# A perceiver step: the first work of each self-attention layer issued from the last tile of the cross-attention layer before it

## The chip, the cores and the metric

The kernel runs on one core of a Trainium2 chip. Its engines have queues of their own and meet through semaphores: TensorE (PE) multiplies and transposes, VectorE (DVE) and ScalarE (ACT) read its PSUM banks, GpSimd (POOL) works in SBUF, SyncE (SP) issues most transfers. The metric is the device time of the core in microseconds, the median of several runs.

## The reference

Six stages on x (32 sequences x 64 tokens x 256), each of the form `x = x + stage(layernorm(x))`:

```python
x = x + _L0_xattn_ref(_layernorm(x), ctx_1024, ctx_1024, ...)   # cross attention, 32 x 256 keys, 16 heads of 16
x = x + _L0_attn_ref(_layernorm(x), ...)     # self attention over 64 tokens, plus a second layernorm of its input
x = x + _L0_ffn_ref(_layernorm(x), ...)      # 8 experts, the top 2 of each token
x = x + _L1_xattn_ref(_layernorm(x), ctx_1024, ctx_1024, src_mask, pad_mask, ...)   # cross attention with masks
x = x + _L1_attn_ref(_layernorm(x), ...)     # self attention, causal
x = x + _L1_ffn_ref(_layernorm(x), ...)      # 8 experts, each picks its 256 tokens
```

All of it is float32. An attention is: query, key and value projections of the normed rows, scores by head, softmax, product with the values, output projection, residual.

## The kernel before

x stays in SBUF as 16 tiles (NT) of 128 tokens; a tile holds BT = 2 sequences. The six stages run one after the other, and each stage has one function for each engine (`cross_tensor`, `self_tensor`, `cross_scalar` and so on), in which the order of that engine's queue is written out by hand. Nothing schedules at run time: an engine issues its instructions in the order of the text, and a `wait_ge` holds up all that stands behind it in that queue.

**Cross layers** (lines 187 to 668; layer 1 is unmasked, layer 2 masked). A tile has two batches, b = 2t and 2t + 1. For each of them TensorE makes the key (`key`, L215) and two halves of the value (`value`, L224), the scores of 16 heads (`scores`, L237), turns the exponentials (`turns`, 16 transposes, L251) and multiplies them with V (`product`, L265 and, with the scale rows that POOL made, L272). `output` (L279) of a tile is issued in the tile after it. VectorE takes the maxima (L454, or L463 and L469 with masks), adds V's bias (L474), copies two of the four turned banks (`first_turns`, L480), scales the context (L488, L489) and adds the output to x, after which it takes the statistics of the finished rows (L76 to L79) for the next layer's norm. ScalarE takes the exponentials (L372), evicts key and query (L358, L351) and copies the other two turned banks (`second_turns`, L380). POOL scales (L595), spreads queries (L587) and masks.

**Self layers** (lines 683 to 1054). A tile: transpose the normed rows y (L689), copy them to SBUF (`yT`, L830), query and key in one bank (`query_key`, 16 matmuls of 128 columns, L698), eviction with bias (L835, L839), V in the same bank (L707, evicted by VectorE at L925 or L927), spread by POOL (L1018), scores (L724), maxima (L909, in the causal layer after L905), 16 exponentials (L852), turns, product, output. `transpose_y` and `query_key` run two tiles ahead of the scores.

**Norms.** `rstd_gpsimd` (L91) is a power of -0.5 on POOL over columns of the statistics, one column for a tile; `y_vector` (L101) on VectorE waits for it and writes y. The first self layer also adds a second norm of its input: `norm_scales` (L996 to L998, with one more power) and `bias` (L1006 to L1010, four operations for a tile) on POOL. VectorE's `norm(t)` waits for `bias(t - 2)` there, since it overwrites the y that `bias` reads.

**The hand-over from a cross layer to the self layer behind it**, as it was:

- VectorE's `start_vector` (L105, called at L560, after the last `reciprocal`) makes y of tiles 0 and 1, and for that waits for POOL's roots of two tiles, which POOL issues behind its last scaling (L1037). `first_turns(31)` stands behind it.
- TensorE does `turns(31)`, `product(31)`, `output(15)`, and then opens the self layer: `transpose_y(0)`, `transpose_y(1)`, `query_key(0)`, `value(0)`, `query_key(1)`, and tile 0 with `scores(0)` (L799 to L807).
- POOL does `spread(0)`, the roots of the other 14 tiles, which need the statistics of the last tile, then `norm_scales`, `bias(0)`, `bias(1)`.
- VectorE opens with `norm(2)`, which needs the 14 roots and, in the first layer, `bias(0)`; behind it stands the copy of V of tile 0 (L963, L964). `query_key(1)` waits for that copy, since V lies in the bank that it writes.

Of the kernel before, what the change touches and what calls it, by code (L numbers as in the profile page):

```python
# [12 lines left out]
P = 128  # L13
# [53 lines left out]

NORM = ["chain", "stats_chain", "rstd_ready", "y_ready"]
# [35 lines left out]

def start_vector(nc, dve, m, L):  # L105

    for t in range(L.first_norms):
        y_vector(nc, dve, m, m.y[:, t, :], t, L)
# [78 lines left out]
def cross_tensor(nc, pe, m, L, s):  # L187
# [95 lines left out]
    def tile(t, odd, first=False, last=False):  # L283
# [17 lines left out]
        scores(b + 1, odd, 1, first)  # L301
        if not last:
            key(t + 1, 1 - odd, 0)
# [4 lines left out]
        value(b + 1, odd, 1, 0)  # L308
        turns(b, 0, b + 1)
# [30 lines left out]
def cross_scalar(nc, act, m, L, s):  # L340
# [42 lines left out]
    def tile(t, first=False, last=False):  # L383
# [12 lines left out]
        if L.masked:  # L396
            exps(b, 0, range(2, PG))
        exps(b + 1, 1, range(2 if L.masked else PG))
        if not last:
            key(b + 2, 0)  # L400
# [19 lines left out]
def cross_vector(nc, dve, m, L, s, following, before_last=None):  # L420
# [81 lines left out]
    def tile(t, odd, first=False, last=False, last_but_one=False):  # L502
# [5 lines left out]
        if another and not L.masked:  # L508
            norm_stats(t + 2)
        if not (first and L.early):  # L510
# [56 lines left out]
def cross_gpsimd(nc, pool, m, L, s):  # L567
# [53 lines left out]
    def tile(t, first=False, last_but_one=False, last=False):  # L621
# [21 lines left out]
        if another:  # L643
            bias(t + 2)
    if L.early:
# [37 lines left out]
def self_tensor(nc, pe, m, L, s, following, router):  # L683
    n = L.first

    def transpose_y(t, odd):
        pe.wait_ge(m.norm.y_ready, L.ys + t + 1)
        for d in range(DC):
            last = nc.tensor.transpose(m.bank[YO][:, d * P:(d + 1) * P], m.y[:, odd, d * P:(d + 1) * P],  # L689
# [21 lines left out]
    def scores(t, odd, first=False):  # L711
# [7 lines left out]
        for g in range(DC):  # L719
            for c in range(BT):  # L720
                for j in range(PG):
# [4 lines left out]
                    if g == DC - 1 and c == BT - 1:  # L726
                        last.then_inc(s.scores_in_psum, 1)

# [1422 lines left out]
```

## Time and profile before

| | |
|---|---|
| median of 3 runs | 1238.31 us (1237.68 to 1241.76) |
| the profiled execution | 1236.71 us |
| its span, first to last instruction | 1234.9 us |
| mean granted TensorE clock | 0.925 of full speed (2.4 GHz) |
| busy: PE, PEld, DVE, ACT, POOL | 1089.3, 933.1, 785.6, 701.4, 437.7 us |
| first cross layer ends, first self layer begins | about 298 to 327 us |
| second cross layer ends, second self layer begins | about 873 to 894 us |

The profile gives each instruction its engine, line, start and duration. Busy time is summed by engine; PE's includes overlapped ends of pipelined matmuls. The chain of waits goes back from the last instruction of the span, at each step to what released it; "issue" in it is time for which the profile shows no releaser. The windows view gives busy time by engine in a chosen stretch, with the granted clock.

### The profile page before, as it was taken

What the parts mean: (1) busy time and instruction counts of PE and PEld (TensorE: products, weight loads), DVE (VectorE), ACT (ScalarE), POOL (GpSimd) and SP (SyncE); (2) the same over time, 40 slices, a digit from 0 to 9 for tenths busy, and PEclk for the clock granted to TensorE, in tenths of its full rate; (3) what the DMA queues carried; (4) which work ended last, traced back from release to release, by engine and by line L of the source; (5) the groups of instructions that cost most, each with busy time, mean ns of one, the idle gap of its engine ahead of it and who ended that gap; (6) DMA issues with size and microseconds to landing.
All of it is one profiled execution on the core that took longest, in us unless ns stands there. A gap on an engine that the chain in (4) does not pass through costs nothing.

```text
span 1234.9 us, 41450 instructions
## 1 busy us (share of the span) xinstructions
PE 1089.3 (88%) x15438; PEld 933.1 (76%) x15438; DVE 785.6 (64%) x2677; ACT 701.4 (57%) x2794; POOL 437.7 (35%) x554
## 2 busy tenths in 40 slices
PE   6999999998599974998899999999789988169996
PEld 4888888886588863897688888888587877148885
DVE  5777767675266656464789898887457774764211
ACT  4666766674499851232567676767389983012231
POOL 2122222210666620543555555553223330012332
PEclk9999999999799985899799999999889996569998
DMA  5441010101000010443222222234000004014551
GB/s 190 155 185 45 25 34 25 34 17 37 1 3 2 2 49 22 115 132 106 73 83 64 85 68 83 62 85 163 2 2 3 0 2 137 3 27 159 170 175 18
DMA packets 49732, 81.67 MB, mean 66 GB/s; under 512 B 7504, under 2 KB 39408, under 8 KB 46704
## 3 DMA queue, kind: packets, MB, share of 16 engines
q1 hardware_dynamic: 43168, 66.94, 16.2%
q0 software_dynamic: 6480, 13.57, 5.0%
q8 instruction: 57, 0.93, 0.3%
q14 instruction: 27, 0.22, 0.1%
HBM read 66.86 MB, written 13.63 MB: 65 GB/s over the span
## 4 chain that ended last, share of the span: by engine, by line
PE 75%; DVE 10%; ACT 6%; issue 5%; POOL 2%; DMA 1%; DVEq 0%; POOLq 0%; ACTq 0%
PE aux L215 9%; PE scores L251 9%; PE aux L224 9%; PE scores L237 6%; PE aux L265 5%; PE aux L1658 5%; PE scores L1669 4%; ACT sb_probs L852 4%; PE aux L1254 3%; PE aux L206 3%; PE scores L1264 3%; PE aux L698 3%; PE aux L279 2%; PE aux L756 2%; DVE sb_shifted L905 2%
## 5 line engine op out<-in xcount | busy, mean ns | idle before, releaser
L372 ACT ACTIVATE sb_probs<-scores,sb_neg_max 128x256 f32<-128x256 f32 x256 | 117.8, 489 | 94.2 <-DVE sb_neg_max L454 94.2
L372 ACT ACTIVATE sb_probs<-sb_probs,sb_neg_max 128x256 f32<-128x256 f32 x256 | 126.9, 504 | 55.5 <-DVE sb_neg_max L469 55.5
L224 PE MATMUL aux<-sb_proj,sb_ctx_slots 128*128 128x256 f32 x512 | 132.1, 381 | 0.5 <-DVE sb_V L474 0.5
L215 PE MATMUL aux<-sb_ctx_slots,sb_proj 128*128 128x256 f32 x512 | 127.7, 393 | 0.0
L251 PE MATMUL scores<-sb_shapes,sb_probs 128*128 128x128 f32 x1024 | 124.4, 273 | 2.4 <-ACT sb_probs L372 2.4
L251 PEld LDWEIGHTS scores<-sb_shapes,sb_probs 128*128 128x128 f32 x1024 | 115.3, 140 | 11.6 <-ACT sb_probs L372 5.2
L595 POOL TENSOR_TENSOR sb_inv_rows<-sb_inv_sum,sb_shapes 128x256 f32<-128x256 f32 x64 | 39.4, 616 | 204.7 <-DVE sb_inv_sum L494 204.7
L215 PEld LDWEIGHTS aux<-sb_ctx_slots,sb_proj 128*128 128x128 f32 x512 | 94.5, 194 | 21.7 <-issue 10.9
L224 PEld LDWEIGHTS aux<-sb_proj,sb_ctx_slots 128*128 128x128 f32 x512 | 90.6, 191 | 9.8 <-DVE sb_V L474 1.1
L463 DVE CUSTOM_DVE_ANT_0 sb_probs<-scores,sb_add_mask 128x256 f32<-128x256 f32 x256 | 93.7, 419 | 5.3 <-issue 5.3
L454 DVE TENSOR_REDUCE sb_neg_max<-scores 128x2 f32<-128x512 f32 x128 | 79.5, 684 | 21.0 <-PE scores L237 21.0
L852 ACT ACTIVATE sb_probs<-sb_shifted,sb_neg_tile_max 128x64 f32<-128x64 f32 x256 | 85.1, 334 | 2.8 <-DVE sb_neg_tile_max L909 1.1
L698 PE MATMUL aux<-sb_yT,sb_proj 128*128 128x128 f32 x512 | 72.2, 298 | 15.7 <-DVE sb_V L925 10.3
L480 DVE COPY sb_pT<-scores 128x512 f32<-128x512 f32 x128 | 82.2, 683 | 0.4
L698 PEld LDWEIGHTS aux<-sb_yT,sb_proj 128*128 128x128 f32 x512 | 65.8, 208 | 20.1 <-DVE sb_V L925 11.1
L237 PE MATMUL scores<-sb_K,sb_qbd 32*128 32x256 f32 x1024 | 75.5, 408 | 5.0 <-issue 2.5
L265 PEld LDWEIGHTS aux<-sb_pT,sb_V 128*32 128x32 f32 x4096 | 60.2, 110 | 25.3 <-issue 20.2
L1025 POOL TENSOR_TENSOR sb_inv_rows<-sb_tile_inv,sb_shapes 128x512 f32<-128x512 f32 x32 | 33.6, 1049 | 128.7 <-DVE sb_tile_inv L914 128.7
L1714 ACT ACTIVATE sb_yT_all<-aux,sb_cols 128x256 f32<-128x256 f32 x64 | 30.4, 475 | 81.7 <-PE aux L1658 81.7
L380 ACT ACTIVATE sb_pT<-scores 128x512 f32<-128x512 f32 x128 | 70.3, 610 | 11.4 <-PE scores L251 11.2
L474 DVE TENSOR_TENSOR sb_V<-aux,sb_rows 128x256 f32<-128x256 f32 x128 | 53.6, 419 | 35.9 <-PE aux L224 35.0
L852 ACT ACTIVATE sb_probs<-scores,sb_neg_tile_max 128x64 f32<-128x64 f32 x256 | 76.0, 358 | 0.0
(235 smaller groups left out, 2555.0 us busy)
## 6 DMA issues: line engine op xcount, KB each, us to landing
sb_ctx_slots<-in_ctxT SPq DMA_DIRECT2D x64, 256.0 KB, 3.4
sb_w<-in_mix_w SPq DMA_DIRECT2D x16, 1024.0 KB, 7.0
sb_keep_drop<-mask_rows SPq DMA_DIRECT2D x32, 256.0 KB, 3.6
o_rows<-sb_pT SPq DMA_DIRECT2D x39, 128.0 KB, 2.3
sb_w<-in_mix_w SPq DMA_DIRECT2D x2, 2048.0 KB, 8.5
sb_proj<-in_proj SPq DMA_DIRECT2D x3, 1024.0 KB, 5.1
y_rows<-sb_y SPq DMA_DIRECT2D x16, 128.0 KB, 1.7
y_rows<-sb_z SPq DMA_DIRECT2D x16, 128.0 KB, 1.7
```

The lines of the kernel that those rows point to most:

```text
L215: last = nc.tensor.matmul(m.ring[0][:, g * S2:(g + 1) * S2], L.wk[:, d, g * P:(g + 1) * P], m.ctxT[:, slot, d, :], start=d == 0, stop=d == ...
L224: last = nc.tensor.matmul(m.ring[1][:, k * D:(k + 1) * D], m.ctxT[:, slot, d, k * P:(k + 1) * P], L.wv[:, d, :], start=d == 0, stop=d == D ...
L237: last = nc.tensor.matmul(m.scores[:, j * 512 + g * S2:j * 512 + (g + 1) * S2], m.qbd[rows, odd, c, g, :], m.K[rows, c, g, :], start=True, ...
L251: last = nc.tensor.transpose(m.scores[:, r * 512 + n * P:r * 512 + (n + 1) * P], m.probs[:, c, 2 * r + j, k * P:(k + 1) * P], m.ident[:, :])
L265: nc.tensor.matmul(m.context[32 * j:32 * j + 32, g * S:(g + 1) * S], m.V[:, c, k, head_columns(p, a)], m.pT[:, p // 2, p % 2, k, a * S:(a ...
L372: last = nc.scalar.activation(m.probs[:, c, p, :], source, ACT.Exp, bias=m.neg_max[:, c, 2 * j + g:2 * j + g + 1], accum_out=m.row_sum[:, ...
L380: nc.scalar.activation(m.pT[:, r, :, :, :], m.scores[:, r * 512:(r + 1) * 512], ACT.Identity).then_inc(s.pT_second_ready, 1)
L454: nc.vector.tensor_reduce(m.neg_max[:, c, 2 * j:2 * j + 2], bank, AX_X, ALU.max, negate=True).then_inc(s.max_ready, 1)
L463: nc.vector.tensor_tensor_reduce(out=m.probs[:, c, g * PG + j, :], in0=m.scores[:, j * 512 + g * S2:j * 512 + (g + 1) * S2], in1=m.add_mas ...
L480: nc.vector.tensor_copy(m.pT[:, r, :, :, :], m.scores[:, r * 512:(r + 1) * 512]).then_inc(s.pT_first_ready, 1)
L698: last = nc.tensor.matmul(m.bank[QK][:, at + g * P:at + (g + 1) * P], weight[:, d, g * P:(g + 1) * P], m.yT[:, odd, d, :], start=d == 0, s ...
L852: last = nc.scalar.activation(m.probs[:, odd, p, c * S:(c + 1) * S], source, ACT.Exp, bias=m.neg_tile_max[:, odd, k:k + 1], accum_out=m.ti ...
```

## The change

Each self layer's functions are cut in two. A set of parts (`self_parts_*`) is shared, and a small set of steps (`self_start_*`) is handed to the cross layer's function as `start`, which issues them from its last tile or right behind it. The self layer's function then begins without them. The roots are split anew: columns 0 to 12 (`EARLY = NT - 3`) are taken by POOL at the end of cross tile 14, columns 13 to 15 within the self layer's tile 0; `norm_scales` is split in the same way. The first two tiles' transposes go to two halves of bank QK, which is the cross layer's key bank, and no longer one after the other to bank YO. The counts that the `z_chain` semaphore waits for, and a few arguments, are adapted. The core of the diff:

```diff
+EARLY = NT - 3
 def y_vector(nc, dve, m, y, t, L):
-        dve.wait_ge(m.norm.rstd_ready, L.rstd_at if isinstance(t, int) and t < 2 else L.rstd_rest)
+        dve.wait_ge(m.norm.rstd_ready, L.rstd_at if isinstance(t, int) and t < EARLY else L.rstd_rest)
-def start_vector(nc, dve, m, L):
...
 def cross_tensor(nc, pe, m, L, s, start):    # in tile(t, odd, first, last)
         scores(b + 1, odd, 1, first)
+        if last:
+            start.transpose_y(0)
+            start.transpose_y(1)
         if not last:
             key(t + 1, 1 - odd, 0)
         if not first:
             output(t - 1)
         value(b + 1, odd, 1, 0)
+        if last:
+            start.query_key(0)
         turns(b, 0, b + 1)
         value(b + 1, odd, 1, 1)
         product(b, 0, first)
...
     tile(NT - 1, 1, last=True)
+    start.value(0)
     turns(B - 1, 1)
+    start.query_key(1)
     pe.wait_ge(s.v_ready, (L.done * B + B) * KT)
     product(B - 1, 1)
+    start.scores()
     pe.wait_ge(s.x_done, L.done * NT + NT - 1)
     output(NT - 1)
...
 def cross_scalar(nc, act, m, L, s, start):
+        if last:
+            if not L.masked:
+                exps(b + 1, 1, range(1))
+            start.yT(0)
+            start.yT(1)
+            exps(b + 1, 1, range(0 if L.masked else 1, PG))
+            second_turns(b)
+            act.wait_ge(s.qbd_ready, (L.done * NT + NT) * BT)
+            start.query_key(0)
+            return
         exps(b + 1, 1, range(2 if L.masked else PG))
...
 def cross_vector(nc, dve, m, L, s, start, before_last=None):
             norm_stats(t + 2)
+        if last:
+            dve.wait_ge(s.yT_in_psum, L.done * NT + NT)
+            start.y(0)
+            start.y(1)
         if not (first and L.early):
             value(b, 0, 0)
...
     reciprocal(B - 1, 1)
-    dve.wait_ge(s.yT_in_psum, L.done * NT + NT)
-    start_vector(nc, dve, m, following)
+    start.value()
     first_turns(B - 1)
+    start.norm()
     context(B - 1, 1)
+    start.maxima()
     output(NT - 1)
...
 def cross_gpsimd(nc, pool, m, L, s, start):
             drop_keys(b + 1, 1)
+        if last:
+            start.norm_scales()
+            start.bias(0)
+            start.bias(1)
...
+        if last_but_one:
+            start.rstd()
...
+def self_start_tensor(nc, pe, m, L, s):
+    part = self_parts_tensor(nc, pe, m, L, s)
+    def query_key(t):
+        if t == 0:
+            pe.wait_ge(s.yT_ready, L.first + 2)
+        else:
+            pe.wait_ge(s.v_ready, L.first + 1)
+        if t == 0:
+            pe.wait_ge(L.weights_loaded, 16)
+        part.query_key(t, t)
+    return Named(transpose_y=lambda t: part.transpose_y(t, t, m.bank[QK][:, t * D:(t + 1) * D]), query_key=query_key,
+                 value=lambda t: part.value(t, t), scores=lambda: part.scores(0, 0, True))
+def self_start_scalar(nc, act, m, L, s):
+    def yT(t):
+        act.wait_ge(s.yT_in_psum, L.first + 2)
+        part.yT(t, t, m.bank[QK][:, t * D:(t + 1) * D])
+    return Named(yT=yT, query_key=lambda t: part.query_key(t, t))
+def self_start_vector(nc, dve, m, L, s):
+    return Named(y=lambda t: y_vector(nc, dve, m, m.y[:, t, :], t, L), value=lambda: part.value(0, 0),
+                 norm=lambda: part.norm(2, 0), maxima=lambda: part.maxima(0, 0))
+def self_start_gpsimd(nc, pool, m, L, s):
+    def norm_scales():
+        part.norm_scales(False)
+        if L.normed:
+            pool.wait_ge(m.consts_ready, 3)
+    return Named(rstd=lambda: rstd_gpsimd(nc, pool, m, L.stats_before, 0, EARLY), norm_scales=norm_scales,
+                 bias=lambda t: part.bias(t, t))
...
 def self_tensor(nc, pe, m, L, s, following, router):    # in tile(t, slot, stage)
-        if stage != "end":
-            scores(t, odd, stage == 0)
+        if stage not in (0, "end"):
+            scores(t, odd)
...
-    transpose_y(0, 0)
-    pe.wait_ge(s.yT_ready, n + 1)
-    transpose_y(1, 1)
-    pe.wait_ge(L.weights_loaded, 16)
-    query_key(0, 0)
-    value(0, 0)
-    pe.wait_ge(s.v_ready, n + 1)
-    query_key(1, 1)
     tile(0, 0, 0)
...
 def self_gpsimd(nc, pool, m, L, s, following):
-    rstd_gpsimd(nc, pool, m, L.stats_before, 0, 2)
     spread(0, 0)
-    rstd_gpsimd(nc, pool, m, L.stats_before, 2, NT)
-    if L.normed:
-        pool.wait_ge(m.norm.rstd_ready, L.rstd_rest)
-        norm_scales()
-        pool.wait_ge(m.consts_ready, 3)
-    bias(0, 0)
-    bias(1, 1)
     tile(0, 0, 0)
+    rstd_gpsimd(nc, pool, m, L.stats_before, EARLY, NT)
+    norm_scales(True)
     tile(1, 1)
```

`self_scalar` loses its opening `yT(0)`, `yT(1)`, `query_key(0)`, and `self_vector` its opening `norm(2)`, `value(0)` and the maxima of tile 0.

## Rows read from the trace of the kernel before

**Rows 1.** Windows view: stretch: length, busy us (instructions) of PE, PEld, DVE, ACT, POOL, clock, DMA.

```profile
298.00:326.80 28.80, 13.98 (x181) 12.29 (x178) 6.04 (x19) 4.50 (x13) 15.39 (x19) 0.76 0.13 37
320.70:324.50 3.80, 3.77 (x20) 3.55 (x20) 0.00 (x0) 0.00 (x0) 1.75 (x3) 0.50 0.00 0
340.00:420.00 80.00, 79.42 (x1702) 70.05 (x1702) 51.56 (x146) 72.81 (x402) 52.94 (x75) 1.00 0.01 2
873.00:893.90 20.90, 13.21 (x162) 11.57 (x162) 5.97 (x19) 4.13 (x13) 7.01 (x8) 0.79 0.00 2
```

**Rows 2.** Chain of waits, first hand-over: start us, us, what.

```profile
289.63 1.11 PE scores L237 x16
...
291.44 3.77 ACT sb_probs L372 x16
...
310.42 2.56 POOL sb_rstd L91
...
318.90 0.73 POOL sb_x L1010
...
320.73 3.78 PE aux L698 x16
...
326.44 0.38 ACT sb_yT L830
...
326.83 4.86 ACT sb_probs L852 x32
...
335.51 4.75 ACT sb_probs L852 x32
```

**Rows 3.** Chain of waits, second hand-over and the tiles behind it.

```profile
863.03 1.20 PE scores L237 x16
...
882.90 2.56 POOL sb_rstd L91
...
892.43 0.74 DVE sb_shifted L905
...
893.91 5.42 ACT sb_probs L852 x32
...
900.36 0.75 DVE sb_shifted L905
...
910.15 0.75 DVE sb_shifted L905
...
918.36 0.75 DVE sb_shifted L905
```

**Rows 4.** Chain of waits: TensorE's groups at full clock, and two neighbouring self tiles.

```profile
340.39 1.12 PE scores L724 x32
...
353.41 1.98 PE aux L698 x16
...
360.88 1.98 PE aux L698 x16
...
838.95 0.37 PE aux L199 x2
...
858.30 0.86 PE aux L224 x4
859.16 1.75 PE scores L251 x16
...
861.78 1.03 PE aux L265 x64
862.81 0.22 PE aux L272 x16
```

**Rows 5.** Line L101 by its durations (ns: least, median, most); timeline of POOL and of DVE.

```profile
L101 DVE TENSOR_SCALAR sb_y<-sb_x,sb_moments,sb_rstd x64: 401/412/814, 8.1 to 999.4; 128x256 f32 x40, 128x256 f32<-128x256 f32 x24
...
284.98 0.62 POOL L595 TENSOR_TENSOR sb_inv_rows<-sb_inv_sum,sb_shapes 128x256 f32<-128x256 f32 x1 [9.05 <-DVE sb_inv_sum L494]
...
860.09 1.28 DVE L480 COPY sb_pT<-scores 128x512 f32<-128x512 f32 x2
```

More of the change, by code:

```diff
@@ L397, in tile @@
             exps(b, 0, range(2, PG))
+        if last:
[8 more added lines that the diff above has]
+            return
         exps(b + 1, 1, range(2 if L.masked else PG))
-        if not last:
-            key(b + 2, 0)
+        key(b + 2, 0)
         second_turns(b)
@@ L727, in scores, with self_tensor @@
                         last.then_inc(s.scores_in_psum, 1)
+    return Named(transpose_y=transpose_y, query_key=query_key, value=value, scores=scores)
+def self_start_tensor(nc, pe, m, L, s):
[10 more added lines that the diff above has]
+                 value=lambda t: part.value(t, t), scores=lambda: part.scores(0, 0, True))
+def self_tensor(nc, pe, m, L, s, following, router):
+    n = L.first
+    part = self_parts_tensor(nc, pe, m, L, s)
+    transpose_y, query_key, value, scores = part.transpose_y, part.query_key, part.value, part.scores
     def turns(t, odd):
@@ L869, in tile @@
         exps(t, odd)
-    yT(0, 0)
-    yT(1, 1)
-    query_key(0, 0)
     tile(0, 0, 0)
@@ L910, in maxima, with value, self_vector, stats @@
                                     source, AX_X, ALU.max, negate=True).then_inc(s.max_ready, 1)
+    def value(t, slot):
+        dve.wait_ge(s.v_in_psum, n + t + 1)
+        V, values = heads_apart(m.V[:, slot // 2, slot % 2, :]), heads(m.bank[QK][:, 0:D])
+        if L.bv_row is None:
+            nc.vector.tensor_copy(V, values).then_inc(s.v_ready, 1)
+        else:
+            nc.vector.tensor_tensor(V, values, heads(L.bv_row), ALU.add).then_inc(s.v_ready, 1)
+    return Named(norm=norm, maxima=maxima, value=value)
+def self_start_vector(nc, dve, m, L, s):
+    part = self_parts_vector(nc, dve, m, L, s)
+    return Named(y=lambda t: y_vector(nc, dve, m, m.y[:, t, :], t, L), value=lambda: part.value(0, 0),
+                 norm=lambda: part.norm(2, 0), maxima=lambda: part.maxima(0, 0))
+def self_vector(nc, dve, m, L, s, following):
+    n = L.first
+    part = self_parts_vector(nc, dve, m, L, s)
+    norm, maxima, value = part.norm, part.maxima, part.value
+    def stats(t):
+        dve.wait_ge(s.x_done, t + 1)
+        tile_stats_vector(nc, dve, m, L.stats + t, t)
     def reciprocal(t, odd):
@@ L961, in tile @@
             norm(t + 3, 1 - odd)
-    norm(2, 0)
-    value(0, 0)
     tile(0, 0, 0)
@@ L987, in self_vector, with self_parts_gpsimd, norm_scales @@
     stats(NT - 1)
-def self_gpsimd(nc, pool, m, L, s, following):
+def self_parts_gpsimd(nc, pool, m, L, s):
     n = L.first
-    def norm_scales():
-        link = Link(pool, s.z_chain, 0)
-        link(nc.gpsimd.tensor_tensor(m.z_scale[:, :], m.rstd[:, :], m.rstd[:, :], ALU.mult))
-        link(nc.gpsimd.tensor_scalar(m.z_scale[:, :], m.z_scale[:, :], -EPS, 1.0 + EPS, ALU.mult, ALU.add))
-        link(nc.gpsimd.tensor_tensor(m.z_scale[:, :], m.z_scale[:, :], bc(m.minus_half[:, :], [P, NT]), ALU.pow))
+    def norm_scales(rest):
+        if not L.normed:
+            return
+        first, end, before = (EARLY, NT, 3 + 3 * 3) if rest else (0, EARLY, 0)
+        pool.wait_ge(m.norm.rstd_ready, L.rstd_rest if rest else L.rstd_at)
+        link = Link(pool, s.z_chain, before)
+        scale, rstd = m.z_scale[:, first:end], m.rstd[:, first:end]
+        link(nc.gpsimd.tensor_tensor(scale, rstd, rstd, ALU.mult))
+        link(nc.gpsimd.tensor_scalar(scale, scale, -EPS, 1.0 + EPS, ALU.mult, ALU.add))
+        link(nc.gpsimd.tensor_tensor(scale, scale, bc(m.minus_half[:, :], [P, end - first]), ALU.pow))
     def bias(t, odd):
@@ L1021, in spread, with self_gpsimd @@
                                     ALU.mult).then_inc(s.qbd_ready, 1)
+    return Named(norm_scales=norm_scales, bias=bias, spread=spread)
+def self_start_gpsimd(nc, pool, m, L, s):
+    part = self_parts_gpsimd(nc, pool, m, L, s)
+    def norm_scales():
[4 more added lines that the diff above has]
+                 bias=lambda t: part.bias(t, t))
+def self_gpsimd(nc, pool, m, L, s, following):
+    n = L.first
+    part = self_parts_gpsimd(nc, pool, m, L, s)
+    norm_scales, bias, spread = part.norm_scales, part.bias, part.spread
     def scale(t):
```

65 lines of the change are left out of this document (30 added, 35 removed).

## The prediction

> **What bounds it now.** I read the windows view first. Between the last cross-attention matmuls and the first exponentials of the self layer, TensorE is busy 13.98 of 28.80 us at the first hand-over and 13.21 of 20.90 us at the second, where in the middle of the first self layer it is busy 79.42 of 80 us [rows 1]. So the two hand-overs are holes in the engine that bounds its neighbours, and the chain of waits says what fills them.
>
> At the first one [rows 2] the last scores of the cross layer end at 289.63 + 1.11 = 290.74. Then everything of the self layer is still to come: POOL's reciprocal roots (2.56 us) for fourteen tiles, `norm_scales`, which holds a root over as many columns again, the four operations of `bias(0)` (0.73 us for the last, ending at 319.63). Only then can VectorE do `norm(2)`, and in its queue the V copy stands behind that, and TensorE's `query_key(1)` (320.73, 3.78 us) behind the copy. The first exponential starts at 326.83. At the second hand-over [rows 3] the scores end at 863.03 + 1.20 = 864.23, the same roots (2.56 us) stand in the chain, but no `norm_scales`; the first exponential starts at 893.91. From scores to exponential it is 36.09 us and 29.68 us.
>
> The clock matters too: `query_key` takes 1.98 us in the middle of the layer [rows 4] and 3.78 us after the hole [rows 2], where the granted clock is 0.50, that is 1.2 GHz [rows 1].
>
> **The change, part by part.** No arithmetic is added or removed except a split of the roots (13 and 3 columns in place of 2 and 14) and of `norm_scales` (13 and 3 in place of 16). No DMA is moved; SP's queue stays as it is. What changes is the order on four queues.
>
> *TensorE.* Behind the last cross scores come now, in its order: two transposed tiles, `output(14)`, `value(31,0)`, `query_key(0)`, `turns(30)`, `value(31,1)`, `product(30)`, the self layer's `value(0)`, `turns(31)`, `query_key(1)`, `product(31)`, the self scores, `output(15)`, then the transposes of tile 2. Prices at full clock [rows 4]: a pair of transposes 0.37; four 256-column matmuls (value or output) 0.86; `turns` 1.75; `product` 1.03 + 0.22 = 1.25; `query_key` 1.98; self scores 1.12. The sum: 3 x 0.37 (transposes) + 5 x 0.86 (three values, two outputs) + 2 x 1.75 + 2 x 1.25 + 2 x 1.98 + 1.12 = 1.11 + 4.30 + 3.50 + 2.50 + 3.96 + 1.12 = 16.49. To this ScalarE's eviction of tile 2's transposes, 0.38 [rows 2], and three hand-offs between engines that I put at 0.2 together (in the chain the exponential follows this eviction directly). That makes 17.1 us from the last cross scores to the first self exponential, if TensorE never waits.
>
> *Does it wait?* ScalarE: the eight exponentials and their reads of the last batch (3.77 us from 291.44 [rows 2]) get two transposes' evictions among them, 2 x 0.38, and so end near 296.0 in the first layer. TensorE gets to the end of `turns(30)` at 290.74 + 0.74 + 0.86 + 0.86 + 1.98 + 1.75 = 296.9, so they hide. Behind them ScalarE copies two banks and evicts query and key; four evictions of 128 columns cost at most the 0.38 of one with 256 each, so 1.5 us, and TensorE has `value(31,1)` and `product(30)`, 2.1 us, in that time. The two sides meet within some tenths: bounds 0 to 1 us a layer, I take 0. VectorE: the V copy of tile 0 hides behind `turns(31)`; the copies of that turn hide behind `query_key(1)`, 1.98 us; `norm(2)` is needed only by the last transposes. POOL: the roots of 13 columns start when its tile 14 is done, and `norm_scales` and two `bias` now stand behind the scaling that ended at 284.98 + 0.62 = 285.6 [rows 5]: about 0.5 + 2.6 + 2 x 3.0 us (an estimate from the root and four operations of 0.73 us each [rows 2]), so to 294.7, and ahead of the next scaling, which `product(30)` needs by 298.8. Hidden by some 4 us less the scaling's 0.62; if that cover were gone, `product(30)` would be late by what is missing. The other three roots go past the queue's `spread(0)`, `spread(1)` and `bias(2)`, and must be ready only for tile 13: nothing.
>
> *What the cross tile loses.* The two norms now stand in VectorE's queue ahead of `first_turns(29)`. A norm costs 0.41 us, at most 0.81 [rows 5], a pair 0.82 to 1.63. In the masked layer the copies of `first_turns(29)` took 1.28 us from 860.09 [rows 5], to 861.37, and `product(29)` started at 861.78 [rows 4]: 0.41 us of slack, so 0.4 to 1.2 us reach the chain; I take 0.4, as VectorE's neighbour POOL is waiting there. In the first layer ScalarE's own copies end later, and I take 0 (bounds 0 and 0.8).
>
> Here a rule of the skill speaks. The slowest norm took 0.81 us where the median took 0.41 [rows 5]. The Trainium skill, "SBUF — State Buffer", section "SBUF: two separate sides", says VectorE and GpSimd share one pair of ports under an exclusive lock, the later one blocked for the other's whole instruction. By that rule both norms could stand behind POOL's work, which is the upper end above, and the sum would be some 1.6 us later in all; the spread of the norm's durations agrees with it.
>
> *First layer*: 290.74 + 17.1 = 307.8 against 326.83: 19.0 us. *Second layer*: 864.23 + 0.4 + 17.1 = 881.7 against 893.91: 12.2 us; its masked maxima take 0.74 us and a reduction, and end before the eviction of tile 2 does.
>
> *What is late next.* The first tile's exponentials are as long as before (4.86 and 5.42 us), and TensorE again waits during them. Exponential to exponential the first layer took 335.51 - 326.83 = 8.68 us against 360.88 - 353.41 = 7.47 in the middle [rows 2, 4]; the second, from maxima to maxima, took 900.36 - 892.43 = 7.93, then 9.79, against 8.21 [rows 3]. With TensorE warm it would get back up to 1.2 and 1.3 us. But POOL and VectorE now do `output(15)`, its statistics and the V copy of tile 1 after the first maxima, ahead of `query_key(2)`: in the second layer that can cost up to 1.8 us (a `query_key` at 3.78 in place of 1.98). Bounds -1.8 to +2.5 in all; I take +0.9, by the two rows of the middle.
>
> **Sum**: 19.0 + 12.2 + 0.9 = 32.1 us. The profiled execution took 1236.71 us (span 1234.9), so 1204.6; the median of the three runs stands 1.6 us above it, so **1206 us**.
>
> **Rivals.**
>
> *Low clock stays longer.* TensorE sits at 1.2 GHz through the moved block's two `query_key` (2 x 1.8 a layer) and two more tiles (1.2 to 1.6 each by the periods above): 7.2 + 5.6 = 12.8, some of which lies in the time before already, so about 10 us worse: 1216. For it: clock 0.50 behind the hole [rows 1]. Against: the block has no gap, and 16 transposes in a row took 1.75 us in the last cross tile [rows 4]. 0.12. The Trainium skill, "TensorE: Matmul & The Clock Gate", section "Part 4: PE-mode transpose", says that the full clock does not engage for PE's transposes; by that rule a block with 38 transposes would take this rival's time. The trace speaks against it: those transposes ran at 0.11 us each, and the matmul groups between them at full speed.
>
> *A queue blocks in the last cross tile.* ScalarE's eviction of query and key stands behind two turns, V behind it on VectorE, `query_key(1)` behind V, `product(31)` behind that: if one is 3 us late in each layer, 1212. For it: the margins above are tenths; against: every step has one. 0.06.
>
> *It does not reach the end*: something behind the self layers, a weight load say, sets the time, and the gain turns into idle time there: 1238. Against: the chain of waits passes through both self layers and behind them through TensorE's matmuls. 0.03.
>
> *Slower*: TensorE is busy 79.42 of 80 us in the first self layer [rows 1]. If the new rhythm of the first tiles left it at 1.2 GHz, each tile there would take up to 7.47 us more; from 32.1 / 7.47 = 4.3 such tiles on the gain is gone, and eight would give 1206 + 60 = 1266. Against: before, the layer left the slow clock in its second tile, and the exponentials take their 4.8 us either way. 0.02.
>
> **Numbers.** My forecast has 0.77, its own range 1201 to 1211 from the bounds above (down by 1.6 for the first tiles and some 3 where I took each step at its longest, up by 2.7, 1.2 and 1 for the tiles, the norms and the key's eviction). With the blocked queue 0.83 lies in 1200 to 1214; the rest is left out. A measurement tells some 0.3% (3.7 us) from no change. Faster: 0.77 + 0.12 + 0.06 = 0.95; the same 0.03; slower 0.02.
>
> **What would show it.** Right: the first exponential some 17 us behind the last cross scores, a TensorE with no wait over 0.5 us in between, `query_key` under 2 us both times, roots of 13 columns in tile 14. Wrong: a wait of TensorE for ScalarE's key eviction or VectorE's V in the last cross tile; granted clock 0.50 ahead of the first exponential; the gap coming back behind tile 1, or behind the self layers as idle time of another engine.

## The result and the profile after

The median of four runs went from 1237.99 us (1234.50 to 1241.76) to 1201.01 us (1200.19 to 1203.37), a ratio of 0.9704 with a 95% interval of 0.9672 to 0.9736: 37.0 us faster. The same two kernels in a later series of runs gave 1234.34 us (9 runs) and 1201.97 us (5 runs), a ratio of 0.9731 (0.9718 to 0.9745): 32.4 us. The forecast was 32.1 us and 1206 us.

First the windows of the changed kernel that answer to [rows 1], in the same columns: the stretch between the last cross scores and the first exponential, at both hand-overs, and the 8.7 us behind the second.

```profile
290.10:306.80 16.70, 16.65 (x285) 14.98 (x286) 10.48 (x27) 8.90 (x31) 9.33 (x15) 1.00 0.20 65
840.70:857.20 16.50, 16.43 (x285) 15.07 (x286) 11.14 (x47) 9.18 (x31) 4.25 (x7) 1.00 0.01 2
857.30:866.00 8.70, 6.36 (x62) 5.77 (x61) 4.27 (x14) 7.20 (x39) 3.42 (x5) 0.80 0.00 1
```

The holes are gone: TensorE is busy 16.65 of 16.70 and 16.43 of 16.50 us, at clock 1.00. Behind the second one the clock falls to 0.80, which it did not do where the block itself runs.

The chain of waits of the changed kernel (start, us, what), which answers to [rows 2] and [rows 3]:

```profile
288.99 1.11 PE scores L233 x16
...
292.43 2.05 PE aux L723 x16
...
301.15 1.79 PE aux L723 x16
...
306.31 0.23 PE aux L714 x2
...
306.56 0.38 ACT sb_yT L873
306.94 4.75 ACT sb_probs L914 x32
314.39 4.75 ACT sb_probs L914 x31
...
842.96 1.78 PE aux L723 x16
...
851.53 1.79 PE aux L723 x16
...
857.32 5.30 ACT sb_probs L914 x32
```

Roots, `norm_scales` and biases no longer stand in the chain. At the first hand-over it goes from the last scores through short steps of VectorE (maxima) and ScalarE (exponentials and evictions) to `query_key(0)` at 292.43, and from there through TensorE's matmuls to ScalarE's last eviction; at the second it passes through TensorE's matmuls from the last scores to that eviction. `query_key` (L723) takes 2.05 and 1.79 us where the second one took 3.78. The first exponential comes at 306.94 instead of 326.83.

Where all the time went, by stretches. A row is one profiled execution; the stretches are worked out from the timeline's starts and ends: the end of the last cross scores, the first and the last exponential of a self layer, the first scores of the second cross layer. (The timeline's ends of matmuls lie up to 0.13 us off the chain's, so 36.12 and 29.81 here are the 36.09 and 29.68 of the prediction.)

| profiled execution | start to last cross scores | hand-over 1 | self layer 1 | to the 2nd cross layer's scores | 2nd cross layer | hand-over 2 | self layer 2 |
|---|---|---|---|---|---|---|---|
| before | 290.71 | 36.12 | 118.87 | 147.62 | 270.78 | 29.81 | 129.13 |
| before, again | 290.85 | 36.24 | 118.40 | 144.72 | 268.80 | 31.14 | 129.52 |
| after | 290.07 | 16.77 | 117.63 | 146.56 | 269.62 | 16.56 | 130.16 |
| after, again | 290.87 | 16.78 | 117.83 | 144.70 | 269.51 | 16.57 | 131.59 |
| first layer alone | 290.15 | 16.77 | 117.41 | 146.20 | 268.63 | 29.81 | 129.07 |
| second layer alone | 290.89 | 37.89 | 118.38 | 146.83 | 269.63 | 16.57 | 130.93 |
| POOL's part alone | 290.55 | 23.31 | 118.71 | 146.56 | 268.95 | 23.16 | 127.64 |
| the order alone | 290.57 | 28.84 | 120.04 | 145.93 | 269.81 | 23.65 | 127.93 |
| after, V of tile 1 first | 290.83 | 16.77 | 119.03 | 146.23 | 268.61 | 16.56 | 128.41 |
| after, fillers at start and end | 290.64 | 16.78 | 116.82 | 146.90 | 269.19 | 16.57 | 127.28 |
| after, V first and fillers | 290.83 | 16.77 | 116.19 | 146.00 | 268.90 | 16.57 | 128.54 |
| after, filler at start | 290.30 | 16.77 | 117.13 | 146.22 | 269.19 | 16.57 | 128.31 |
| before, fillers in the holes | 289.60 | 36.68 | 117.62 | 145.94 | 269.49 | 27.21 | 126.27 |

The hand-overs of the changed kernel agree to 0.01 us in every run that has them. The two middle columns, which no edit touches but for two norms at the end of the second cross layer, differ by up to 2.9 us between two executions of one and the same kernel: that is the scatter against which a gain has to be read. (The stretch behind the last one, to the last instruction in the timeline, is 203.3 to 205.7 us in all of them.)

### The profile page after: what moved, and what is told of

Its sections match the earlier page's. It is cut to its first block, busy times and chain, and to the rows that moved or that the text cites. A ratio compares the mean times of both kernels' runs of the same rounds, so it can differ in the third digit from the quotient of the medians.

```text
span 1199.3 us, 41458 instructions
## 1 busy us (share of the span) xinstructions
PE 1076.4 (90%) x15438; PEld 924.9 (77%) x15438; DVE 786.8 (66%) x2677; ACT 700.5 (58%) x2794; POOL 440.3 (37%) x557
## 4 chain that ended last, share of the span: by engine, by line
PE 78%; DVE 10%; ACT 5%; issue 5%; DMA 1%; POOL 1%; DVEq 0%; POOLq 0%; ACTq 0%
PE scores L247 9%; PE aux L211 9%; PE aux L220 9%; PE scores L233 6%; PE aux L261 6%; PE aux L1749 5%; PE scores L1760 4%; ACT sb_probs L914 4%; PE aux L1345 3%; PE aux L202 3%; PE scores L1355 3%; PE aux L723 3%; PE aux L275 2%; PE aux L806 2%; PE aux L1188 2%
## 5 line engine op out<-in xcount | busy, mean ns | idle before, releaser
L384 ACT ACTIVATE sb_pT<-scores 128x512 f32<-128x512 f32 x128 | 70.1, 609 | 10.7 <-PE scores L247 10.6
L723 PE MATMUL aux<-sb_yT,sb_proj 128*128 128x128 f32 x512 | 68.8, 289 | 3.8 <-DVE sb_V L973 2.3
L261 PE MATMUL aux<-sb_pT,sb_V 128*32 128x64 f32 x4096 | 70.4, 221 | 0.1
```

The source lines that it names most:

```text
L261: nc.tensor.matmul(m.context[32 * j:32 * j + 32, g * S:(g + 1) * S], m.V[:, c, k, head_columns(p, a)], m.pT[:, p // 2, p % 2, k, a * S:(a ...
L384: nc.scalar.activation(m.pT[:, r, :, :, :], m.scores[:, r * 512:(r + 1) * 512], ACT.Identity).then_inc(s.pT_second_ready, 1)
L723: last = nc.tensor.matmul(m.bank[QK][:, at + g * P:at + (g + 1) * P], weight[:, d, g * P:(g + 1) * P], m.yT[:, odd, d, :], start=d == 0, s ...
```

## The experiments

**Are the two holes one budget, and does one hide the other?** One switch by layer, with which each part of the change can be turned off; here in its core, and the values of the four runs:

```diff
-        if last:                      # the moved steps, on PE, ACT and DVE
+        if last and start.moved:      # moved: mode is 'all' or 'order'
...
-        if last_but_one:              # POOL: the early roots, 13 columns or 2
+        if last_but_one and start.mode != 'none':
             start.rstd()
...
+    if L.mode in ('none', 'order'):   # POOL, as before: the late roots, norm_scales, biases
+        rstd_gpsimd(nc, pool, m, L.stats_before, 2, NT)
+        norm_scales(False)
...
+                         mode={1: 'all', 3: 'none'}.get(n),        # first layer alone
+                         mode={1: 'none', 3: 'all'}.get(n),        # second layer alone
+                         mode={1: 'roots', 3: 'roots'}.get(n),     # POOL's part alone
+                         mode={1: 'order', 3: 'order'}.get(n),     # the order alone
```

> Only the first self layer's start is moved; the second hand-over is as before. Theory (two separate holes, each closed by its own block): first exponential of the first self layer 17 us behind the last cross scores, as after the change; the second hand-over again near 29.7 us from scores to exponential. Gain 19.9 us at the hand-over + 1.2 in tile 1, together 21.1, so 1217 us; with the 2.5 us at the end of the first self layer, if they belong to the change, 1214. Rival (the holes are one budget, so that the second layer's start absorbs what the first gives): well over 1220. Rival (the surplus of 2.5 us is the clock's luck): the end of the first self layer takes 1.94 us for its last turns at clock 0.50 again, and 1217.

> Only the second self layer's start is moved. Theory (two separate holes): the gain at the second hand-over alone, 12.5 us less the 1.1 us lost in its first tile, 11.4, so 1226.5 us; the first hand-over takes 36 us as before. Sum with the run that moves the first layer alone: 21.1 + 11.4 = 32.5 of the 36 to 37 us of the whole change; what is missing then is not in either block. Rival (one budget): the two gains add to much more or much less than 36 us.

Measured, with the kernel before at 1236.05 us on that chip: the first layer alone 1212.79 us (1210.44 to 1214.09; ratio 0.9813, 0.9782 to 0.9843), the second alone 1223.51 us (1220.33 to 1224.65; 0.9891, 0.9860 to 0.9922). The gains are 23.3 and 12.5 us, and their sum, 35.8, lies between the two measurements of the whole, 32.4 and 37.0. Each run gained somewhat more than I had expected (21.1 and 11.4). In the table each run has one short hand-over and one long one. So the holes are separate, and the rival of a common budget falls.

The end of the first self layer was in question too, where the profile of before had lost time at the low clock. TensorE's timeline at the last turns of that layer (start, us, what; in brackets the engine's wait ahead of it and what ended that wait), in the kernel before, in the run with the first layer alone, and in the run of before again (told below):

```profile
445.93 1.94 PE L733 MATMUL aux<-sb_shapes,sb_probs 128*128 128x128 f32 x8 [2.51 <-ACT sb_probs L852]
```

```profile
424.56 1.06 PE L795 MATMUL aux<-sb_shapes,sb_probs 128*128 128x128 f32 x8 [2.50 <-ACT sb_probs L935]
```

```profile
445.73 1.06 PE L733 MATMUL aux<-sb_shapes,sb_probs 128*128 128x128 f32 x8 [1.83 <-ACT sb_probs L852]
```

By the first run's expectation the 1.06 speaks for a part of the change; but the kernel before itself took 1.06 there the second time. It was chance: of all the profiles here only the first one of before has it. The wait ahead does not decide it either, since it is 2.51 us in the slow case and 2.50 in a quick one.

**Which ingredient closes the hole: POOL's roots moved ahead, or the order of the other three engines?**

> In both layers POOL's 13 roots, norm_scales and two biases are moved ahead as in the change; TensorE, ScalarE and VectorE keep the order of before. Theory (the hole has two fillings, POOL's chain of roots and the self layer's own serial start, and each has its share): first hand-over some 12 us shorter than before (24 us from scores to exponential), second some 5.7 us shorter (24), together 17.7, so 1220 us. Rival (POOL's roots were the whole hole): both hand-overs near 17 us, 1203. Rival (the roots were not the limit, the order was): under 5 us of gain, 1233 or more.

> In both layers the steps of TensorE, ScalarE and VectorE are moved as in the change, but POOL takes only two tiles' roots early; the other fourteen, norm_scales and biases stand where they stood before. Theory (two fillings): the first exponential needs the transposes of tile 2, these need norm(2), and that waits for the fourteen roots (and in the first layer for the biases): 11 us later than with the whole change at the first hand-over, 6 us later at the second, so 1201 + 17 = 1218 us. Rival (the order was the whole hole): both hand-overs near 17 us, 1203. Rival (roots were the whole hole): as before, 1236 or more.

One thing differs from the text of the first expectation: the two biases go ahead of `spread(0)` only, at the opening of the self layer, and not into the cross tile, since without the moved order the y that they read is not made sooner.

Measured beside the same runs of before: POOL's part alone 1212.40 us (1211.58 to 1212.58; 0.9807, 0.9781 to 0.9834), 23.7 us faster; the order alone 1221.42 us (1219.67 to 1224.61; 0.9891, 0.9861 to 0.9921), 14.6 us faster. The chain of waits of the first of the two, at the first hand-over:

```profile
297.87 1.90 PE scores L247 x16
305.25 1.80 PE aux L735 x16
309.97 2.05 PE aux L735 x16
313.86 4.84 ACT sb_probs L935 x32
```

Here no root is left in the chain, and what remains is the self layer's own serial start: the last turns at 297.87, only at 305.25 the first `query_key`, at 309.97 the second. The chain of the other:

```profile
301.65 1.79 PE aux L735 x16
308.39 2.60 POOL sb_rstd L92
311.65 2.90 POOL sb_z_scale L1105
874.33 2.61 POOL sb_rstd L92
```

Here TensorE has done both `query_key` by 303.4 and then waits for POOL: roots 2.60 us, `norm_scales` 2.90, biases, the norm of tile 2. Each half alone leaves the other filling. At the first hand-over they give 12.81 and 7.28 us, together 20.1 where the whole gives 19.35; at the second 6.65 and 6.16, together 12.8 where the whole gives 13.25. They add up: the two lie one behind the other, not side by side. Both rivals (one of them is the whole hole) fall. My figures for the hand-overs, 24 and 24 us, then 28 and 22.6, missed by about 1 us at most. The time of the first run was a worse miss, 7.6 us under my 1220: the hand-overs gave 19.5 us and not 17.7, before itself ran at 1236 and not 1238, and the second self layer is 1.5 us shorter than before (the rest is within the scatter). The second run came 3.4 us above my 1218, although before itself was 2 us quicker: its hand-overs gave 13.4 us where I had reckoned with about 15.5. In the second self layer both halves have 127.6 and 127.9 us where the whole change has 130.2: the whole change pays something there.

**What does the second self layer pay?** The timeline of TensorE in the changed kernel, behind the second hand-over:

```profile
860.11 3.65 PE L723 MATMUL aux<-sb_yT,sb_proj 128*128 128x128 f32 x16 [2.34 <-DVE sb_V L973]
...
869.90 3.44 PE L723 MATMUL aux<-sb_yT,sb_proj 128*128 128x128 f32 x16
```

It waits 2.34 us for VectorE's copy of V of tile 1, and this and the next `query_key` then run at the low clock: the granted clock is 0.53 from 860.10 to 863.70 and 0.56 from 869.90 to 873.30, and 1.00 between the two. The kernel before was slow at the same two places, behind a shorter wait:

```profile
895.63 3.61 PE L698 MATMUL aux<-sb_yT,sb_proj 128*128 128x128 f32 x16 [0.94 <-DVE sb_V L927]
...
905.39 3.48 PE L698 MATMUL aux<-sb_yT,sb_proj 128*128 128x128 f32 x16
```

(In before again only the first of them was slow: 3.78, then 2.05.) So against before the change adds 1.4 us of wait and does not win the clock back. The timeline of VectorE says what stands ahead of the copy:

```profile
858.42 0.41 DVE L513 TENSOR_TENSOR sb_x<-aux,sb_x 128x256 f32<-128x256 f32 x1
858.88 0.42 DVE L77 BATCH_NORM_STATS2 sb_stats<-sb_x 128x6 f32<-128x256 f32 x1
...
859.63 0.42 DVE L973 TENSOR_TENSOR sb_V<-aux,sb_rows 128x256 f32<-128x256 f32 x1
```

The cross layer's last output (L513) and its statistics take 1.2 us between the maxima and V. Two ways to take the cost away: V ahead of them, or something for TensorE to do (fillers, that is transposes whose result nobody reads). The run with V first also sets the two norms of the masked layer behind `first_turns(29)`, so it changes two things.

```diff
-        if last:                       # the two norms, ahead of first_turns(29)
+        if last and not L.masked:
...
+        if last and L.masked:          # in the masked layer, behind it
+            dve.wait_ge(s.yT_in_psum, L.done * NT + NT)
+            start.y(0)
+            start.y(1)
...
     start.maxima()
+    start.second_value()              # V of tile 1, no longer in the self layer's tile 0
     output(NT - 1)
```

> The changed kernel, in which VectorE copies V of self tile 1 straight behind the first maxima, ahead of the cross layer's last output and its statistics (in the masked layer the two norms also stand behind first_turns(29)). After the change TensorE waits 2.34 us for that copy in the second layer and then takes 3.65 and 3.44 us for the next two query_key, and the layer's exponentials span 130.2 us where the runs with the roots or the order alone have 127.6 and 127.9. Theory (the wait for V lets the clock fall, and the clock costs the layer 2.5 us): the wait about 1.1 us, the next query_key at 2.0 us, the span of the exponentials 127.7, and 0.6 less ahead of the hand-over, together 3 us: 1198 us. Rival (the wait alone counts, the clock falls anyway): query_key still at 3.5, 1 us: 1200. Rival (output(15) comes later and takes what the copy gives): as after, 1201.

```diff
+    def fill(bank):
+        for k in range(16):
+            nc.tensor.transpose(m.bank[bank][:, k % 4 * P:(k % 4 + 1) * P], m.ident[:, :], m.ident[:, :])
...
+            if stage == "end":
+                pe.wait_ge(s.v_ready, n + NT)
+                fill(QK)
             turns(t - 1, 1 - odd)
...
+        if stage == 0:
+            fill(TURN1)
         if ahead2:
             pe.wait_ge(s.v_ready, n + t + 2)
             query_key(t + 2, odd)
```

> The changed kernel with 16 filler transposes (1.75 us of TensorE's time, results not used) where it would wait for the copy of V of tile 1, ahead of query_key(2), and 16 more in the last tile of each self layer, where it waits for the last exponentials. Nothing else is moved. Theory (it is TensorE's idling in that place that lets the clock fall): query_key(2) and query_key(3) of the second layer at 2.0 us in place of 3.65 and 3.44, the span of its exponentials near 127.7 in place of 130.2: 1198.5 us; in the first layer the filler costs up to 0.9 us at query_key(2), which the wait for the exponentials behind it (1.5 us) hides. Rival (the clock falls for what TensorE did earlier, or there is something else that makes query_key slow there): still 3.5 us, and 1201 to 1202.

> The early copy of V and the fillers together. Theory (both serve the same clock): no more than one of them gives, about 1198 us. If the wait and the clock are separate costs: 2.5 from the clock and 1.2 from the wait, 1197.

> The changed kernel again, unaltered, on the chip of these runs. Theory (1 to 2 us of the gain of the profiled pair were the clock's luck at stages that the change does not touch, the router stage and the second cross layer): the two hand-overs at 16.8 and 16.6 us again, and the stretch from the end of the first self layer to the second cross layer's first scores near 146.5, the second cross layer near 269.6, against 147.6 and 270.8 in the profile of before; the median within 2 us of 1201. Rival (the surplus belongs to the change): the same numbers to 0.2 us, and a run of before with 147.6 and 270.8 again.

Measured on one chip, with ratios to the same runs of before: the changed kernel again 1201.97 us (1200.86 to 1202.99; 0.9731, 0.9718 to 0.9745); V first 1199.55 (1194.74 to 1202.14; 0.9704, 0.9682 to 0.9727); fillers 1197.63 (1196.57 to 1200.88; 0.9699, 0.9682 to 0.9717); both 1198.60 (1196.10 to 1200.23; 0.9708, 0.9694 to 0.9723). TensorE's timeline behind the second hand-over, first in the repeat, then with V first, then with the fillers:

```profile
859.15 3.50 PE L723 MATMUL aux<-sb_yT,sb_proj 128*128 128x128 f32 x16 [2.34 <-DVE sb_V L973]
...
868.81 3.58 PE L723 MATMUL aux<-sb_yT,sb_proj 128*128 128x128 f32 x16
```

```profile
859.70 2.05 PE L728 MATMUL aux<-sb_yT,sb_proj 128*128 128x128 f32 x16 [1.12 <-DVE sb_V L978]
...
868.68 2.05 PE L728 MATMUL aux<-sb_yT,sb_proj 128*128 128x128 f32 x16
```

```profile
857.29 1.91 PE L781 MATMUL aux<-sb_shapes 128*128 128x128 f32 x16
859.79 2.05 PE L723 MATMUL aux<-sb_yT,sb_proj 128*128 128x128 f32 x16 [0.60 <-DVE sb_V L982]
...
868.01 2.05 PE L723 MATMUL aux<-sb_yT,sb_proj 128*128 128x128 f32 x16
```

In the repeat the wait of 2.34 us and both slow `query_key` are there again, and the run with the second layer alone has them too (3.58 us behind a wait of 2.35, then 3.52). The wait belongs to the change; the slow `query_key` are what it failed to mend. With the fillers V comes no sooner, TensorE merely has transposes to do meanwhile, and both `query_key` take 2.05 us: the second self layer falls from 131.59 to 127.28 us, and the kernel by 4.3, to the lowest median of these four. The theory that the idling there costs the clock holds for `query_key(2)`. V first removes 1.2 us of the wait and the low clock in the second layer too (128.41), but in its one profile the first layer is 1.3 us longer (119.03 against 117.7), where the scores of tile 1 ran slow behind a wait of 1.85 us:

```profile
312.57 1.58 PE L754 MATMUL scores<-sb_K,sb_qbd 32*128 32x64 f32 x32 [1.85 <-ACT sb_probs L919]
```

The time with V first cannot be told from the repeat's by these runs. Both together give no more than the fillers alone, as expected of two remedies for one cost. The repeat's hand-overs are 16.78 and 16.57 us, as expected; its middle columns are 144.70 and 269.51, and the first was not expected: it lies 1.9 us under the changed kernel's own first profile.

The fillers sit in two places, so one was tried without the other (the same diff without the part for the last tiles):

> The changed kernel with the filler transposes ahead of query_key(2) alone, none in the layers' last tiles. Theory (the 4.3 us that both fillers gave against the changed kernel on the same chip are the clock of the second layer's first tiles): query_key(2) and (3) at 2.05, the span of the second layer's exponentials 127.3 as with both fillers, the first layer's 117.7 as after the change: 1198.5 us. Rival (the fillers at the end of the layers gave a good part): 1200 or more.

Measured: 1197.55 us (1196.34 to 1199.46; ratio 0.9691, 0.9669 to 0.9713, to 1235.22 of before on that chip). The fillers ahead of `query_key(2)` are enough; those in the last tiles give nothing that these runs can tell. By its profile the mechanism is less tidy than the time: `query_key(2)` took 2.05 us, but `query_key(3)`, at 867.27, ran slow again (second self layer 128.31). Shortly ahead of it TensorE waits 1.53 us in this run, and 1.54 in the run with both fillers, where it took 2.05: why the clock falls at this second place in one run and not in another stays open.

```profile
859.07 2.05 PE L723 MATMUL aux<-sb_yT,sb_proj 128*128 128x128 f32 x16 [0.59 <-DVE sb_V L979]
...
867.27 3.68 PE L723 MATMUL aux<-sb_yT,sb_proj 128*128 128x128 f32 x16
```

**Did the change gain by the clock rather than by the order?** The kernel of before with transposes in its holes, ahead of `query_key(1)`, and nothing moved; and before unaltered:

```diff
     value(0, 0)
+    for k in range(24 if L.causal else 88):
+        nc.tensor.transpose(m.bank[TURN1][:, k % 4 * P:(k % 4 + 1) * P], m.ident[:, :], m.ident[:, :])
     pe.wait_ge(s.v_ready, n + 1)
     query_key(1, 1)
```

> The kernel of before, with 88 filler transposes (first self layer) and 24 (second) where TensorE waits for V of tile 0, ahead of query_key(1); their results are not used, and nothing is moved. Theory (the holes are waits, and the low clock behind them only a part of their price): query_key(1) at 2.0 us in place of 3.78 and 3.65 and the scores behind it at 1.1 in place of 1.6 and 2.0, so the first exponential some 2.3 us earlier in the first layer and 3 in the second, and 1 to 2.5 us in each layer's next tiles: 36.1 to 33.8 and 29.8 to 26.9 us at the hand-overs, 6.5 to 8.5 us in all, 1227 us. Rival (the change gains by the clock, and not by the order): most of its 33 to 36 us, near 1205. Rival (the clock after the hole costs nothing that is not hidden): 1235.

> The kernel of before again, unaltered. Theory (the stages that the change does not touch differ from run to run): hand-overs of 36 to 38 and 29.8 us, the stretch between the first self layer and the second cross layer's scores anywhere in 146 to 148 and the second cross layer in 268.5 to 271, not again 147.6 and 270.8 together; near 1235 us. Rival (they are part of the change): 147.6 and 270.8 again.

Measured: 1230.00 us with the transposes (10 runs, 1226.52 to 1235.82; ratio 0.9966, 0.9946 to 0.9987, to 1235.22), a gain of 5.2 us by the medians and 4.2 by the ratio; 1233.50 us for before in its single execution. The timeline of TensorE at the two hand-overs with the transposes, and below it the second hand-over of before, again:

```profile
306.80 3.35 PE L698 MATMUL aux<-sb_yT,sb_proj 128*128 128x128 f32 x16
...
312.40 9.77 PE L806 MATMUL aux<-sb_shapes 128*128 128x128 f32 x88
322.39 2.05 PE L698 MATMUL aux<-sb_yT,sb_proj 128*128 128x128 f32 x16 [0.22 <-DVE sb_V L927]
...
881.89 2.05 PE L698 MATMUL aux<-sb_yT,sb_proj 128*128 128x128 f32 x16 [0.66 <-DVE sb_V L929]
```

```profile
882.90 3.78 PE L698 MATMUL aux<-sb_yT,sb_proj 128*128 128x128 f32 x16 [3.27 <-DVE sb_V L927]
```

`query_key(1)` takes 2.05 us at both hand-overs, so the clock is mended, and the second hand-over shrinks to 27.21 us and its layer to 126.27. The first was a miss: 36.68 us where I had expected 33.8, because in this execution the clock was already low further ahead (0.64 of full speed from 303.3 to 312.3; the first `query_key` took 3.35 us, where before had 1.95), and POOL's chain, which hangs on that, came later. At the second hand-over no low clock is left, from the last scores to the first exponential:

```profile
859.20:886.50 27.30, 21.44 (x314) 18.06 (x310) 13.03 (x55) 9.52 (x31) 8.88 (x11) 1.00 0.01 2
```

The change brings these 27.2 us to 16.57, so 10.6 us there are the moved work's, and the 2.6 us by which they are shorter than in before (3.9 against before again) the clock's. In all the transposes gain about a seventh of what the change gains, and not most of it. Before again has 36.24 and 31.14 us at the hand-overs (the second 1.3 us longer than the first time; from 871.8 to 880.0 the clock was 0.79 there) and 144.72 and 268.80 in the middle columns, 2.9 and 2.0 us less than the first time, the first of them even below my 146 to 148.

## Why the prediction was right

Its likeliest case came about, by its steps. For the terms I take the mean of two executions each of before and after, since one pair is at the mercy of the scatter:

| step | predicted | measured |
|---|---|---|
| first hand-over | 19.0 | 36.18 - 16.78 = 19.4 |
| second hand-over, less the norms ahead of it | 12.2 | 30.48 - 16.57 - 0.7 = 13.2 |
| the tiles behind, first layer | in +0.9 | 118.64 - 117.73 = +0.9 |
| the tiles behind, second layer | in +0.9 | 129.33 - 130.88 = -1.6 |
| sum | 32.1 | 31.9 |

That the sum comes within 0.2 us is luck: the hand-overs gave 1.4 us more than forecast, of which 0.7 is the long second hand-over of before again, and the tiles behind them 1.6 less. The median, 1201.0 us, lies at the lower edge of the stated range of 1201 to 1211.

- **TensorE's block.** Fifteen items by durations of [rows 4] made 16.49 us; in the chain they run from the last scores' end at 290.10 to 306.31 + 0.23 = 306.54, that is 16.44, and the eviction of 0.38 follows. The whole took 16.84 in the chain, against 17.1; the 0.2 that I had allowed for hand-offs is the excess.
- **No wait in the block.** ScalarE's eviction of query and key, which I gave tenths of margin, held nothing up; the "queue blocks" rival had its places but no price.
- **POOL.** I put the end of `bias(1)` at 294.7. The timeline of POOL: the roots in tile 14, the scaling, the last operation of `bias(1)`, the next scaling straight behind, and the last three roots.

```profile
275.25 2.45 POOL L92 TENSOR_TENSOR sb_rstd<-sb_moments,sb_minus_half 128x13 f32<-128x13 f32 x1
284.34 1.00 POOL L613 TENSOR_TENSOR sb_inv_rows<-sb_inv_sum,sb_shapes 128x256 f32<-128x256 f32 x1 [6.65 <-DVE sb_inv_sum L507]
...
293.71 0.73 POOL L1086 TENSOR_TENSOR sb_x<-sb_x,sb_z 128x256 f32<-128x256 f32 x1
294.40 0.61 POOL L613 TENSOR_TENSOR sb_inv_rows<-sb_inv_sum,sb_shapes 128x256 f32<-128x256 f32 x1
...
307.95 0.86 POOL L92 TENSOR_TENSOR sb_rstd<-sb_moments,sb_minus_half 128x3 f32<-128x3 f32 x1
```

  The biases ended at 293.71 + 0.73 = 294.44, and `product(30)` did not wait.
- **The two norms.** I took 0.4 us for the masked layer. The two norms took 0.98 us there, beside POOL's scaling, and in the timeline `product(29)` starts 838.24 - 831.09 = 7.15 us behind the scores ahead of it, where before it was 861.71 - 855.23 = 6.48: 0.7, 0.3 more than I took. I had taken the low end because POOL was waiting, but its scaling fell into the pair (835.84). And the norms delay more than `first_turns(29)`: V's copy stands behind them too, and a `value` of TensorE (837.05) waits 0.28 us for it. With the norms behind `first_turns(29)`, as in the run with V first, it is 839.06 - 832.59 = 6.47 again. In the first layer the pair took 0.67 us, and POOL's scaling beside it 1.00 in place of 0.62: there POOL did the waiting. The Trainium skill, "SBUF — State Buffer", section "SBUF: two separate sides", has VectorE and GpSimd exclude each other on a shared pair of ports. That the one or the other is stretched, by 0.3 to 0.4 us, agrees with it. The upper bound of 1.6 us came about in the run with V first: there the pair began behind a multiplication of POOL, took 1.57 us and ended 0.46 behind it, about one norm. It cost nothing in that place, where `product(29)` no longer waits for it.

```profile
284.19 0.67 DVE L102 TENSOR_SCALAR sb_y<-sb_x,sb_moments,sb_rstd 128x256 f32<-128x256 f32 x2
...
835.68 0.98 DVE L102 TENSOR_SCALAR sb_y<-sb_x,sb_moments,sb_rstd 128x256 f32<-128x256 f32 x2
...
835.84 0.67 POOL L613 TENSOR_TENSOR sb_inv_rows<-sb_inv_sum,sb_shapes 128x256 f32<-128x256 f32 x1 [3.07 <-DVE sb_inv_sum L507]
```

  The same in the run with V first:

```profile
838.45 1.29 POOL L625 TENSOR_TENSOR sb_K<-sb_K,sb_keep_drop 128x512 f32<-128x512 f32 x1 [0.52 <-ACT sb_K L362]
838.63 1.57 DVE L102 TENSOR_SCALAR sb_y<-sb_x,sb_moments,sb_rstd 128x256 f32<-128x256 f32 x2
```

- **The step that failed** is "What is late next", in its second half: "With TensorE warm it would get back up to 1.2 and 1.3". In the first layer exponential to exponential went from 8.68 to 314.39 - 306.94 = 7.45 us, as forecast. In the second TensorE did not stay warm. What came instead is the bound that the step itself named, `output(15)`, its statistics and V ahead of `query_key(2)`, at a `query_key` of 3.65 in place of 1.98, and then once more for the tile after, as in the kernel before (3.61 and 3.48), with a wait of 2.34 us in place of 0.94. The term was 0.9 - 1.6 = -0.7 instead of +0.9, and the fillers, with which both `query_key` take 2.05 us, gain 4.3 us by medians.
- **The low clock rival** was wrong for the block (1.00 throughout) and right for the place behind it, in one layer out of two.
- **The surplus.** In the profiled pair the gain is 35.7 us and not 32.1. Of this 2.2 us lie in the two middle columns of the table, and 0.6 ahead of the first hand-over, where nothing had changed; in the pair of repeats those columns give 0.0 and -0.7. So nothing ties the surplus to the change; it is of the size of the scatter, most of all that of the kernel before, whose medians ran from 1234.3 to 1238.0 us on four occasions, the last three on different chips. Which of the clock's dips made each of these differences is not settled.

## What to carry to other kernels

At a seam between two stages look for the engine that bounds both and add up what it still has to do there: if the rest of the time is other engines' serial work, the seam can shrink to that sum, and the sum can be forecast to some tenths from durations in the neighbouring stages. Two serial fillings in one seam must both be moved; either alone leaves the other. Behind the closed seam look at the first place where the bounding engine waits again: here, at a wait of 2.3 us, holding the clock made the kernel 4.3 us faster, and if nothing useful can be put in front of such a wait, idle transposes can pay.

## What was not expected of the hardware

- Transposes whose result nobody reads hold the clock. In the kernel of before with transposes 88 of them took 9.77 us, 0.11 each. A short window ahead of that stretch and the stretch itself, and below them the same window in the kernel before, where TensorE waits there (columns as in [rows 1]):

```profile
309.80:312.30 2.50, 1.18 (x7) 0.94 (x7) 0.00 (x0) 1.14 (x4) 1.42 (x3) 1.00 0.00 0
312.40:322.10 9.70, 9.70 (x89) 9.53 (x87) 0.72 (x2) 0.00 (x0) 9.05 (x10) 1.00 0.01 2
```

```profile
312.40:322.10 9.70, 1.37 (x6) 1.37 (x7) 0.96 (x2) 0.00 (x0) 8.90 (x12) 0.50 0.00 0
```

  The clock, of full speed, is 1.00 ahead of the transposes and stays there through 9.7 us of hardly anything else, where it is 0.50 in the kernel before; the `query_key` behind them takes 2.05 us in place of 3.78. The Trainium skill, "TensorE: Matmul & The Clock Gate", section "Part 4: PE-mode transpose", says that full clock does not engage for transposes; these rows say otherwise. (The trace lists them as MATMUL and does not show the engine's mode.)
- The length of a wait alone does not tell whether the clock falls. The last turns of the first self layer took 1.94 us behind a wait of 2.51 in one run and 1.06 behind 2.50 in another (lines above), while the scores behind a wait of 1.85 us took 1.58, slowed already, where they take 1.12 at full clock [rows 4].

- POOL's power costs by the column: 2.45 us for 13 columns and 0.86 for three, so (2.45 - 0.86) / 10 = 0.16 us a column, and 0.4 beside that. Splitting the roots costs little.
